# Another order of steps in the opening and in the SyncE queue of a transformer kernel: value copies, key projection, weight split, key and query moves

## The diff under test

`split_low 2` goes from ahead of the queries' split of tile 0 to behind it. `project 2` (both halves) goes from ahead of the first `maxima` to behind its first two steps, with the copy of those keys and `move_k_high 2`. `values_taken 2` goes from behind `move_max 0, 0` to behind `maxima 0, 6`. `save_v 0` goes from behind `maxima 1, 4` to the start, `save_v 1` and `save_v 2` each come a place or more sooner, `load_kv 4` sooner and `load_kv 5` later, `save_k 2` sooner. In round 1 the moves are in another order, `move_k_low 3` two steps sooner; in the last rounds `move_q_low` is two steps later.

```diff
@@ round_plan @@
     after[1 if late else 0].insert(0, ("norm", n - 2, 1))
+    if n == 1:
+        after[1] = [("move_q_high", 3), ("move_k_high", 3), ("move_q_low", 3), ("move_k_low", 3)]
+        after[3].remove(("move_k_low", 3))
+    if late:
+        after[1].remove(("move_q_low", n + 2))
+        after[3].insert(0, ("move_q_low", n + 2))
@@ START @@
-          ("route", 0, 0), ("route", 0, 1), ("project_taken", 0, 1), ("move_k_high", 0), ("project_v", 0, 1), ("values_taken", 0),
+          ("route", 0, 0), ("route", 0, 1), ("project_taken", 0, 1), ("move_k_high", 0), ("project_v", 0, 1), ("values_taken", 0), ("save_v", 0),
           ("project", 1, 0), ("project", 1, 1), ("project_taken", 1, 0), ("project_taken", 1, 1)]
 START += [("route", 0, i) for i in range(2, ROUTE_STEPS)]
-START += [("split_w", 2), ("ranks", 0), ("project_v", 1, 0), ("select", 0), ("split_k", 0, 1), ("split_low", 2), ("move_k_low", 0),
+START += [("split_w", 2), ("ranks", 0), ("project_v", 1, 0), ("select", 0), ("split_k", 0, 1), ("move_k_low", 0),
           ("gather", 0), ("gathered", 0), ("select", 1), ("project_q", 0), ("q_taken", 0), ("move_q_high", 0),
-          ("project_v", 1, 1), ("gather", 1), ("project", 2, 0), ("gathered", 1), ("project_q", 1), ("project", 2, 1), ("values_taken", 1),
-          ("split_k", 1, 0), ("split_k", 1, 1), ("split_q", 0), ("move_q_low", 0), ("load_q", 2), ("save_k", 0), ("move_k_high", 1),
-          ("move_k_low", 1), ("gates_made", 0), ("q_taken", 1), ("move_q_high", 1), ("split_q", 1), ("move_q_low", 1),
-          ("project_taken", 2, 0), ("project_taken", 2, 1), ("move_k_high", 2), ("select", 2)]
+          ("project_v", 1, 1), ("gather", 1), ("gathered", 1), ("project_q", 1), ("values_taken", 1),
+          ("split_k", 1, 0), ("split_k", 1, 1), ("split_q", 0), ("move_q_low", 0), ("split_low", 2), ("load_q", 2), ("save_k", 0), ("move_k_high", 1),
+          ("move_k_low", 1), ("gates_made", 0), ("q_taken", 1), ("move_q_high", 1), ("split_q", 1), ("move_q_low", 1), ("select", 2)]
@@ BEHIND @@
-    ("move_max", 0, 0): [("save_k", 1), ("values_taken", 2), ("split_k", 2, 0)],
-    ("move_max", 0, 1): [("split_k", 2, 1), ("move_k_low", 2), ("load_kv", 4)],
+    ("maxima", 0, 0): [("project", 2, 0)],
+    ("maxima", 0, 1): [("project", 2, 1), ("project_taken", 2, 0), ("project_taken", 2, 1), ("move_k_high", 2)],
+    ("move_max", 0, 0): [("save_k", 1), ("save_v", 1), ("load_kv", 4), ("split_k", 2, 0)],
+    ("move_max", 0, 1): [("split_k", 2, 1), ("move_k_low", 2)],
     ("maxima", 0, 4): [("project_v", 2, 0)],
     ("maxima", 0, 5): [("project_v", 2, 1)],
+    ("maxima", 0, 6): [("values_taken", 2)],
...
-    ("maxima", 1, 4): [("save_v", 0)],
+    ("maxima", 1, 4): [("save_k", 2)],
...
-    ("move_max", 1, 0): [("save_v", 1), ("load_kv", 5)],
-    ("move_max", 1, 1): [("save_v", 2)],
+    ("move_max", 1, 0): [("save_v", 2)],
+    ("move_k_low", 3): [("load_kv", 5)],
```

## The program it belongs to

```
x = x + L0_xattn(layernorm(x), ctx)            # 16 heads, rotary
x = x + L0_ffn(layernorm(x))                   # below
x = x + L1_xattn(layernorm(x), ctx)            # 8 heads, norm, gelu
x = x + L1_ffn(layernorm(x))                   # three layers of signs

def L0_ffn(x):                                 # 8 experts, top 2 per token, 16 heads of 16
    h = relu(layernorm(x @ rW1.T + rb1)); probs = softmax(h @ rW2.T + rb2)
    tp, ti = top_k(probs, 2); gates = one_hot(ti) * tp / tp.sum()
    for each expert e:
        q = x @ qw.T + qb; k = x @ kw.T + kb; v = x @ vw.T + vb
        o = softmax(q @ k.T / sqrt(16)) @ v
        acc += (o @ ow.T + ob) * gates[e]
    return acc
```

## The kernel as it stood

| | before |
|---|---|
| time, median of 3 (lowest to highest) | 389.76 us (386.34 to 392.61) |
| profiled execution: time, span of the slowest core (5) | 385.26 us, 383.4 us |
| spans of the 8 cores | 373.3 to 383.4 us |
| granted TensorE clock, mean of a core | 0.963 to 0.982 |
| PE, DVE, ACT, POOL busy, share of the span | 87%, 67%, 52%, 42% |
| DMA moved | 60.76 MB, mean 159 GB/s |

### Its profile

The page is one execution under the profiler, slowest core; times in us unless marked ns, Lnnn a source line. Parts: engine busy times, 40 slices in busy tenths (PEclk is TensorE's granted clock), DMA queues, the critical chain, the costliest instruction groups (busy, mean ns, idle before and its releaser), DMA issues. The chain is left out here.

```text
span 383.4 us, 9001 instructions; the slowest of 8 cores (373.3 to 383.4 us)
## 1 busy us (share of the span) xinstructions
PE 334.8 (87%) x3603; PEld 255.7 (67%) x3603; DVE 257.5 (67%) x463; ACT 197.6 (52%) x336; POOL 160.0 (42%) x175
## 2 busy tenths in 40 slices
PE   1979798978799979999999998798888899999996
PEld 0726677856466756767677674566555577898996
DVE  2559974896888747789776785575687565575224
ACT  1323644723476626676667564555555572535331
POOL 0047806243529328357576716252613622020334
PEclk9989999998999969999999998998999899999999
DMA  6780001789699985868778798859597220000000
GB/s 134 216 228 24 0 2 27 182 246 251 181 268 309 283 294 134 268 188 207 273 201 280 179 316 184 208 119 267 126 301 258 80 58 15 2 0 3 2 0 29
DMA packets 39045, 60.76 MB, mean 159 GB/s; under 512 B 5955, under 2 KB 23195, under 8 KB 36891
## 3 DMA queue, kind: packets, MB, share of 16 engines
q1 hardware_dynamic: 32853, 48.24, 43.9%
q0 software_dynamic: 1776, 9.96, 9.8%
q10 hardware_dynamic: 4374, 1.98, 2.1%
HBM read 24.10 MB, written 15.99 MB: 105 GB/s over the span
## 5 line engine op out<-in xcount | busy, mean ns | idle before, releaser
L1559 DVE TENSOR_REDUCE experts_nmx<-ps 128x2 f32<-128x1024 f32 x88 | 106.1, 1216 | 50.3 <-PE ps L1346 48.8
L1458 ACT ACTIVATE experts_prob<-ps 128x1024 f32<-128x1024 f32 x88 | 89.8, 1024 | 60.5 <-PE ps L1360 55.6
L1360 PE MATMUL ps<-experts_qs,experts_ks 99*128 99x128 bf16 x704 | 56.0, 224 | 10.0 <-DMA experts_qs<-experts_nm 5.3
L1346 PE MATMUL ps<-experts_ks,experts_qs 96*128 96x512 bf16 x176 | 54.8, 395 | 10.8 <-issue 4.6
L1360 PEld LDWEIGHTS ps<-experts_qs,experts_ks 99*128 99x128 bf16 x704 | 42.3, 100 | 29.4 <-issue 13.8
L1378 PE MATMUL ps<-experts_prob,experts_values 128*32 128x128 f32 x1152 | 43.4, 282 | 1.4 <-ACT experts_prob L1458 1.4
L126 PE MATMUL ps<-main_const 128*128 128x128 f32 x298 | 40.9, 286 | 1.2 <-PEq L994 0.6
L1378 PEld LDWEIGHTS ps<-experts_prob,experts_values 128*32 128x32 f32 x1152 | 29.5, 111 | 17.1 <-issue 12.0
L126 PEld LDWEIGHTS ps<-main_const 128*128 128x128 f32 x298 | 38.2, 199 | 3.6 <-issue 2.6
L1830 POOL TENSOR_TENSOR experts_nd<-experts_nd 128x128 f32<-128x128 f32 x21 | 9.9, 472 | 68.3 <-DVE experts_nd L1591 68.2
L989 POOL TENSOR_TENSOR expert_weights_w_low<-expert_weights_w_raw,expert_weights_w_high 128x1024 fp32r<-128x1024 f32 x8 | 19.9, 2481 | 13.7 <-ACT expert_weights_w_high L983 13.7
(11 more groups left out here) (302 smaller groups left out, 648.9 us busy)
## 6 DMA issues: line engine op xcount, KB each, us to landing
experts_ks<-experts_parts_k SPq DMA_DIRECT2D x48, 256.0 KB
k_kept<-experts_parts_k SPq DMA_DIRECT2D x8, 768.0 KB, 7.1
v_kept<-experts_values SPq DMA_DIRECT2D x6, 1024.0 KB, 7.3
expert_weights_w_raw<-in_e_kv SPq DMA_DIRECT2D x8, 512.0 KB, 5.8
experts_nd<-experts_out_sb SPq DMA_DIRECT2D x44, 64.0 KB
experts_qs<-experts_parts_q SPq DMA_DIRECT2D x36, 64.0 KB
expert_weights_wq<-in_e_q SPq DMA_DIRECT2D x8, 256.0 KB, 5.4
expert_weights_wo<-in_e_o SPq DMA_DIRECT2D x8, 256.0 KB, 6.2
```

The lines of the kernel that those rows point to most:

```text
L1346: last = nc.tensor.matmul(pair_of("maxima", m, a)[:, j, :], qs[m % QK_DEEP][0:SPLIT_ROWS, 2 * a + j, :], ks[m % QK_DEEP][0:SPLIT_ROWS, 2 * ...
L1360: last = nc.tensor.matmul(pair_of("attend", m, a)[:, j, p * T:(p + 1) * T], ks[m % QK_DEEP][:, HC * c + h, k * P:(k + 1) * P], qs[m % QK_D ...
L1458: nc.scalar.activation(prob[:, k, :, :].rearrange("p (j h) n -> p j (h n)", j=2), pair_of("attend", m, a), ACT.Exp, scale=DH ** -0.5).then ...
L1559: nc.vector.tensor_reduce(nmx[:, 2 * a:2 * a + 2], pair_of("maxima", m, a), AX.X, ALU.max, negate=True)\
```

## Measured

Run time went up by 1.2%.

| | before | changed |
|---|---|---|
| time, median of 19 runs each | 387.06 us | 390.93 us |
| ratio, 95% interval | | 1.0116 (1.0089 to 1.0143) |
| profiled execution: span of the slowest core | 383.4 us | 390.8 us |
| spans of cores 4 to 7 | 378.6 to 383.4 us | 378.7 to 385.4 us |
| busy PE, DVE, ACT, POOL | 87, 67, 52, 42% | 87, 66, 51, 41% |

The kernel became 1.2% slower, some 4.5 us.

What follows compares the result with a forecast made beforehand. The prediction held that what bounds the kernel changes from stage to stage. From 389.8 us it took 0.4 for the opening and 2.8 for round 1, the late query move counted as nothing: 386.6 us, range 381.5 to 391.0.

Steps and rivals of the forecast that it cites:

- a term that the prediction set to nothing: Last rounds: moving the low parts of the queries two steps later was counted as costing nothing.
- The opening: First stage: projection cost, allowed delay and sooner copy of values 2 together were to come out near -0.4 us.
- the cost of projecting keys 2 between the score steps: Opening: projection of about 3.3 us in two halves, each about 1.2 us hidden by a reduction; charged 1.5 us.
- The gain of 2.4 us from copying values 2 sooner: Opening: values 2 copied ahead of the first maximum should free the last score step some 2.4 us sooner.
- The first scores: Opening: released by a DMA of the queries, so projecting keys 2 later would not bring them forward.
- the 0.5 us allowed for their delay: Opening: early copy of values 0 puts 1 MB before the moves of keys 0 and queries 0; 0.5 us allowed.
- its way to the slower side: First rounds: early copies hold keys, queries and maxima back, about 3 us in each of three; 399 us; over 2% slower 0.04.
- Round 1: Ahead of tile 3: 3.21 us stall read as waiting for keys 3's low parts, leaving 2 to 3 us sooner; -2.8 us.

## Review

### Why the prediction was wrong

The forecast was 386.6 us, 0.8% faster than the 389.8 us of the first three runs; the kernel is 1.2% slower. That its 390.9 us lie just inside the stated range (381.5 to 391.0) says nothing for the mechanism: two terms were wrong, both towards slower.

**The main cause is a term that the prediction set to nothing.** In the last rounds the change lets SyncE, which issues its transfers in one order, move the low parts of the queries two steps later. The prediction counted this as nothing and gave no reason. With this part alone undone the changed kernel is level with before (ratio 1.0026, 0.9980 to 1.0072, against 1.0116 with it); with this part alone added to the kernel before, the ratio is 1.023 (1.0098 to 1.0362). For tiles 9 and 10 the move is issued late and lands slowly: on core 4 tile 10's parts were ready at 269.5 us, issued at 275.15 behind a 1 MB weight load in the same queue, and the scores began at 287.4, after 6.97 us of idle TensorE; tile 9 to 10 took 23.6 us instead of 17.0. With the weight load put behind the move it took 20.9 us. The Trainium skill's page "DMA: Bandwidth & Descriptors", section "Queues, rings and completion order", says that each DMA engine takes the descriptors of one ring in order and turns between rings packet by packet. The trace agrees with the first half: behind the issue at 275.15 us SyncE's queue ran 4096 byte weight packets for 5 us before any 512 byte packet of the queries.

Nor was that part a plain loss, which the prediction missed too. In the round ahead of tile 8 SyncE no longer holds the second half of tile 6's maxima behind the queries of tile 8, and tile 7 to 8 took 18.6 us instead of 21.6. TensorE's wait for these maxima, 0.7 to 4.6 us, is there on every core of the four kernels with the early move for tile 8 and on none of the four with the late one. With the later move kept for tile 8 alone, the kernel measured 381.9 us (four executions) against 385.4 before, too few for an interval.

**The opening was put at -0.4 us and cost 4.4 us by tile 2** (2 to 5 us over all profiled executions). The step that failed is the cost of projecting keys 2 between the score steps. It was put at 1.5 us, since a reduction on VectorE was to hide 1.2 us of each half. It cost 4.1 us: the fifth score step of tile 0 came 8.4 us after the first instead of 4.3 (3.4 to 4.4 us in five executions with this order). The gain of 2.4 us from copying values 2 sooner did come: from the fifth to the last score step of tile 0 it took 6.6 us instead of 8.9. The first scores did not come forward, as said, and the 0.5 us allowed for their delay did not show either (22.7 us from the first projection of keys, 22.8 before). What the sum left out is the first attend step. The projection let ScalarE send tile 0's maxima 4.1 us later, and these then met the copy of values 1 and the load of weights 4 in the DMA engines: TensorE waited 3.90 us for them on core 5 and 2.7 to 3.9 us on all cores, where it had not waited. With that copy and load back in their later places the wait was gone and the first attend step came 2.7 us sooner. The prediction had named this, copies that hold keys, queries and maxima back, as its way to the slower side, for three rounds at 3 us each; it happened in the first round alone, and rounds 1 and 2 won time.

**Round 1 was right in size, and nothing contradicts its cause.** TensorE's stall ahead of tile 3 (3.21 us) was forecast to give 2.8 us; tile 2 to 3 became 3.5 us shorter. The prediction read the stall as a wait for the last parts of keys 3, which the sooner value copies and the key moves in front would send 2 to 3 us sooner. They were sent 4.0 us sooner (13.5 us after tile 2's first score step instead of 17.5), and the stall went on all 8 cores. With the new order of round 1 alone they were sent only 0.5 us sooner, the stretch shortened by 0.6 us and the ratio was 0.9997 (0.9941 to 1.0052); so the order alone does not do it, and the rest of the change is needed. Which of the sooner copies matters was not separated; the copy of values 1 is not needed for it.

Taken together: the opening loses 4.4 us, rounds 1 and 2 win 4.6 back, and the last rounds lose 6.1 in the profiled execution, where the kernel as a whole lost 4.5 in the medians.

### What to carry to other kernels

A move that one sequencer issues in order has two prices: the steps it waits behind before issue, and the bytes ahead of it in the same queue after. Before calling a postponed transfer free, list what its new place puts ahead of it, and compare the landing time with its first reader, for every round it applies to: here the same edit won about 3 us in one round and lost about 9 in the next two. When one part of a change is run alone, look whether it moved the event that it was to move: the new order of round 1 alone sent the keys only 0.5 us sooner, so its level time says little of what the stall waited for. Large copies moved forward cost where they then stand ahead of a critical transfer, even a small one (6 KB of maxima), and may help where they no longer do; here the first was tested, the second goes with the gain of round 1.

### What the runs showed of the hardware

- A 6 KB transfer on ScalarE's own queue was not protected from 1.5 MB issued some 2 us earlier on SyncE's. Sent at 94.83 us on core 5, its first packet of 256 bytes started at 99.80 us and its last was through at 102.75; in the first 5 us 593 packets of SyncE's queue started. The attend step that reads it began at 103.69 us. On the 8 cores it was 6.9 to 7.9 us from sending to the last packet, and 1.6 to 3.2 us with that copy and load in their later places. In the kernel before it was 4.2 to 6.3 us, and no core waited for it. The same page and section of the Trainium skill have the DMA engines turn between queues packet by packet; in this trace ScalarE's first packet ran only after these 5 us.
- The wait ahead of tile 10 was 6.97 us with 1 MB of weights ahead in the queue and 3.88 us with them behind, on core 4 (5.4 to 7.2 and 1.9 to 4.2 us on the 8 cores).
- TensorE pays for such waits twice. In the windows of core 4 of the changed kernel the granted clock is 1.00 until 284 us, 0.74 in the next 3 us, in which PE does nothing, and 0.50 (the lower of its levels, 1.2 GHz of 2.4) behind the wait:

```profile
276.00:280.00 4.00, 3.65 (x72) 2.30 (x61) 3.93 (x7) 2.22 (x4) 1.06 (x2) 1.00 1.01 336
280.00:284.00 4.00, 0.45 (x8) 0.27 (x5) 1.44 (x5) 1.36 (x2) 0.00 (x0) 1.00 1.02 327
284.00:287.00 3.00, 0.00 (x0) 0.00 (x0) 0.00 (x0) 0.00 (x0) 0.00 (x0) 0.74 1.12 279
287.00:291.00 4.00, 3.58 (x32) 2.13 (x36) 2.02 (x2) 1.02 (x1) 0.00 (x0) 0.50 0.42 145
```

  The score step at 287.42 us took 1.03 us; one at a granted clock of 1.00 (94.99 us on core 5) took 0.60.
